# The scored context of a recurrent stage made in the last part of the mixture ahead of it

## What was changed

The 32 products of the scored context and their copies by ScalarE move out of the first block of `context_lstm` into the end of `scattered_experts` of the first mixture, where they stand in place of the 18 + 15 products of `stay_busy`; the layer norm behind them no longer runs its own `stay_busy` either. They use the banks 5, 6, 7 and 2. The scored context (32 x 257 floats in each partition) is therefore allocated before the mixture's buffers. To make it fit, the expert weights of the first mixture get two buffers in place of four, the rows fetched back share the memory of `slot_of`, the layer norm writes into `z`, and the buffers of the gates are allocated after the attention. What the LSTM computes is the same.

```diff
@@ -43,7 +43,7 @@
 DROP = 0.8
 E1 = 9
 
-FIRST_SEM, LAST_SEM = 122, 250
+FIRST_SEM, LAST_SEM = 124, 250
 MOST_SEMS = 40
 FIRST = 1
 WARM_UP = 2
@@ -339,7 +339,27 @@
     def __init__(self, env, stack, ctxT, rows_done, rows_ready):
         self.env, self.ctxT = env, ctxT
         self.rows_done, self.rows_ready = rows_done, rows_ready
+        self.stack = stack
         self.rows = env.sb(stack, "projected_ctx", [P, BATCH, 2, D])
+
+    def room_for_keys(self, keys_done, keys_ready):
+        self.keys_done, self.keys_ready = keys_done, keys_ready
+        self.keys = self.env.sb(self.stack, "scored_ctxT", [P, BATCH, KEYS])
+
+    def keys_on_tensor(self, pe, banks):
+        nc = self.env.nc
+        for b in range(BATCH):
+            if b >= len(banks):
+                pe.wait_ge(self.keys_ready, b - len(banks) + 1)
+            nc.tensor.matmul(self.env.PS[:, banks[b % len(banks)], 0:KEYS], self.env.w("L2x_q"), self.ctxT[:, b, :],
+                             start=True, stop=True).then_inc(self.keys_done, 1)
+
+    def keys_on_scalar(self, act, banks):
+        nc = self.env.nc
+        for b in range(BATCH):
+            act.wait_ge(self.keys_done, b + 1)
+            nc.scalar.activation(self.keys[:, b, :], self.env.PS[:, banks[b % len(banks)], 0:KEYS], ACT.Copy, scale=0.5
+                                 ).then_inc(self.keys_ready, 1)
 
     def rows_on_tensor(self, pe, first, banks):
         nc, PS = self.env.nc, self.env.PS
@@ -1797,7 +1817,7 @@
 
 
 def scattered_experts(env, X, Y, onto, z, scale, shift, gates, gatesT, places, kept, capacity, scratch, dram, b2,
-                     n_experts, hidden, func, ahead=2):
+                     n_experts, hidden, func, products=None):
 
 
 
@@ -1813,17 +1833,19 @@
     token_rows, by_token, listed, scattered = scratch
     n_tiles = n_experts * slot_tiles
     XIN, SLOTS_OUT, HIDDEN, B2, SPARE = 0, (1, 4), (2, 3), (5, 6), 7
+    KEYS_IN = (5, 6, 7, 2)
     chosen, numbers = kept
     slots = [P, TILES, C]
     full = [P, 2 * TILES, n_experts]
     with ExitStack() as s:
-        wt = [env.sb(s, f"expert{i}", [P, cols]) for i in range(ahead)]
-        slot_of = [env.sb(s, f"slot_of{i}", slots) for i in range(2)]
+        wt = [env.sb(s, f"expert{i}", [P, cols]) for i in range(2)]
+        both_slots = env.sb(s, "slot_of", [P, 2, TILES, C])
+        slot_of = [both_slots[:, i, :, :] for i in range(2)]
         xinT = env.sb(s, "slots_inT", [P, C])
         h = env.sb(s, "hidden", [P, n_f, C])
         y = env.sb(s, "slots_out", [P, n_tiles, D])
-        back = (slot_of[0] if capacity > P else env.sb(s, "back", [P, TILES, 2 * D]))[:, :, :].rearrange(
-            "p t c -> p (t c)").rearrange("p (n t d) -> p n t d", n=2, d=D)
+        back = both_slots[:, :, :, :].rearrange("p i t c -> p (i t c)")[:, 0:2 * TILES * D].rearrange(
+            "p (n t d) -> p n t d", n=2, d=D)
         row_of_slot = env.sb(s, "row_of_slot", [P, n_tiles], mybir.dt.uint32)
         work = env.sb(s, "row_work", full)
         row_sum = env.sb(s, "row_sum", [P, 2 * TILES])
@@ -1832,18 +1854,18 @@
         names = ("b2_done", "slots_known", "rows_known", "xin_done", "xin_ready", "fc1_done", "hidden_ready", "fc2_done",
                  "y_ready", "list_read")
         S = {n: env.sem(s, n) for n in names}
-        loaded = [env.sem(s, f"expert_loaded{i}") for i in range(ahead)]
+        loaded = [env.sem(s, f"expert_loaded{i}") for i in range(2)]
         fetched = [env.sem(s, f"fetched{i}") for i in range(4)]
         norm = onto(s)
         with nc.Block() as block:
             @block.sync
             def _(sp):
-                for e in range(ahead):
+                for e in range(2):
                     sp.dma_start(wt[e][:, :], dram[e, :, :]).then_inc(loaded[e], 16)
                 for e in range(n_experts):
-                    if e + ahead < n_experts:
+                    if e + 2 < n_experts:
                         sp.wait_ge(S["fc2_done"], e + 1)
-                        sp.dma_start(wt[e % ahead][:, :], dram[e + ahead, :, :]).then_inc(loaded[e % ahead], 16)
+                        sp.dma_start(wt[e % 2][:, :], dram[e + 2, :, :]).then_inc(loaded[e % 2], 16)
                     if e == n_experts // 2 - 1:
                         sp.wait_ge(listed, 2 * TILES * LOADED)
                         sp.dma_start(row_of_slot[:, :], token_rows[0:2 * TOKENS, :].rearrange("(p c) o -> p (c o)", p=P)
@@ -1870,8 +1892,8 @@
                 stay_busy(env, 6, SPARE)
                 dispatch(0)
                 for e in range(n_experts):
-                    x, w = e % 2, e % ahead
-                    pe.wait_ge(loaded[w], (e // ahead + 1) * LOADED)
+                    x, w = e % 2, e % 2
+                    pe.wait_ge(loaded[w], (e // 2 + 1) * LOADED)
                     pe.wait_ge(S["xin_ready"], e + 1)
                     for f in range(n_f):
                         last = nc.tensor.matmul(PS[:, HIDDEN[f // 2], f % 2 * C:(f % 2 + 1) * C],
@@ -1891,10 +1913,13 @@
                             last = nc.tensor.matmul(PS[:, SLOTS_OUT[x], i * D:(i + 1) * D], h[:, f, i:C:slot_tiles],
                                                     wt[w][:, at:at + D], start=f == 0, stop=f == n_f - 1)
                     last.then_inc(S["fc2_done"], 1)
-                stay_busy(env, 18, SPARE)
-                for i in range(3):
-                    pe.wait_ge(fetched[i], LOADED)
-                    stay_busy(env, 5, SPARE)
+                if products is not None:
+                    products.keys_on_tensor(pe, KEYS_IN)
+                else:
+                    stay_busy(env, 18, SPARE)
+                    for i in range(3):
+                        pe.wait_ge(fetched[i], LOADED)
+                        stay_busy(env, 5, SPARE)
                 norm.on_tensor(pe)
 
             @block.scalar
@@ -1908,9 +1933,11 @@
                             act.wait_ge(S["fc1_done"], 2 * e + f // 2 + 1)
                         at = hidden + n_f * D + f
                         nc.scalar.activation(h[:, f, :], PS[:, HIDDEN[f // 2], f % 2 * C:(f % 2 + 1) * C], func,
-                                             bias=wt[e % ahead][:, at:at + 1])
+                                             bias=wt[e % 2][:, at:at + 1])
                     act.drain()
                     act.sem_inc(S["hidden_ready"], 1)
+                if products is not None:
+                    products.keys_on_scalar(act, KEYS_IN)
                 norm.on_scalar(act)
 
             @block.vector
@@ -2000,11 +2027,9 @@
     batch_of_row = env.c("batch_of_row")
     GATES, CTX, OUT = (0, 7), 5, 6
     TURNED, SCORES = (1, 2), (3, 4)
-    KEYS_IN = (1, 2, 6, 7)
     HALF = 4
     with ExitStack() as s:
-        keysT = env.sb(s, "scored_ctxT", [P, BATCH, KEYS])
-        rows = products.rows
+        keysT, rows = products.keys, products.rows
         lastrow = env.sb(s, "projected_ctx_last", [P, D])
         gx = env.sb(s, "gates_of_x", [P, SEQ + 1, 4, BATCH])
         w_a = env.sb(s, "w_attn", [P, 4 * P])
@@ -2030,7 +2055,7 @@
         in_half = [env.sb(s, f"row_in_half{x}", [P, 1]) for x in range(2)]
         last_prob = [env.sb(s, f"last_prob{x}", [P, 1]) for x in range(2)]
         cx = env.sb(s, "ctx_sum", [P, D])
-        names = ("weights_ready", "gx_done", "gx_ready", "keys_done", "keys_ready", "last_rows_done", "cleared",
+        names = ("weights_ready", "gx_done", "gx_ready", "last_rows_done", "cleared",
                  "gates_done", "tanh_ready", "c_ready", "tanh_c_ready", "h_ready", "h_spread", "scored",
                  "top_ready", "exped", "turned", "pT_ready", "summed", "cx_ready",
                  "out_done", "attn_ready", "outs_turned")
@@ -2067,17 +2092,11 @@
 
             @block.tensor
             def _(pe):
-                for b in range(BATCH):
-                    if b >= 4:
-                        pe.wait_ge(S["keys_ready"], b - 3)
-                    nc.tensor.matmul(PS[:, KEYS_IN[b % 4], 0:KEYS], w("q"), ctxT[:, b, :], start=True, stop=True
-                                     ).then_inc(S["keys_done"], 1)
                 pe.wait_ge(S["cleared"], 1)
                 for j in range(4):
                     last = nc.tensor.matmul(PS[32 * j:32 * j + 8, CTX, 0:D], ctxT[:, 8 * j:8 * j + 8, KEYS - 1],
                                             w("oc"), start=True, stop=True)
                 last.then_inc(S["last_rows_done"], 1)
-                pe.wait_ge(S["keys_ready"], BATCH)
                 for i in range(4):
                     for half in range(2):
                         n = 2 * i + half
@@ -2089,10 +2108,6 @@
 
             @block.scalar
             def _(act):
-                for b in range(BATCH):
-                    act.wait_ge(S["keys_done"], b + 1)
-                    nc.scalar.activation(keysT[:, b, :], PS[:, KEYS_IN[b % 4], 0:KEYS], ACT.Copy, scale=0.5
-                                         ).then_inc(S["keys_ready"], 1)
                 act.wait_ge(S["weights_ready"], 1)
```

(25 more changed lines are left out.)

## The computation

```python
# level 1, mixture: every token's two best experts, 128 slots for each expert
buf = scatter(z_by_expert)                       # (16, 128, 128)
h = gelu(einsum('ecd,edf->ecf', buf, fc1_w) + fc1_b)
y = einsum('ecf,efd->ecd', h, fc2_w) + fc2_b
x = x + hidden + gate1 * y[expert1, slot1] + gate2 * y[expert2, slot2]

# level 2, LSTM over a layer-normed x, attending to the context
for t in range(32):
    gates = [x[:, t], attn] @ w_ih.T + b_ih + h @ w_hh.T + b_hh
    i, f, g, o = split(gates)
    c = sigmoid(f) * c + sigmoid(i) * tanh(g)
    h = sigmoid(o) * tanh(c)
    scores = (h @ Wq) . context                  # scored context = context @ Wq.T, the same for every t
    ctx = softmax(scores) @ context
    attn = tanh([ctx, h] @ w_out.T + b_out)
```

## The kernel as it stood

| | |
|---|---|
| median of 3 runs | 1307.09 us (1306.38 to 1310.84) |
| the profiled execution | 1311.77 us, its span 1310.0 us |
| PE busy | 1139.3 us (87%) |
| DVE busy | 683.2 us (52%) |
| ACT busy | 460.8 us (35%) |
| POOL busy | 169.3 us (13%) |
| mean granted clock of TensorE | 0.95 of full speed |

### Profiler output for the unedited kernel

One profiled execution on the slowest core, in us unless ns is written; L12 is line 12 of the kernel. 1 busy time (PEld: TensorE's weight loads), 2 busy tenths in 40 slices (PEclk: granted clock), 3 DMA queues, 4 the chain that ended last, 5 costly groups with the idle time before them and its releaser, 6 DMA issues. The chain is left out here.

```text
span 1310.0 us, 40862 instructions
## 1 busy us (share of the span) xinstructions
PE 1139.3 (87%) x17731; PEld 805.1 (61%) x17731; DVE 683.2 (52%) x2090; ACT 460.8 (35%) x1259; POOL 169.3 (13%) x242
## 2 busy tenths in 40 slices
PE   5988886999978899889889999999887789878699
PEld 3777553787755799555555555555554569545466
DVE  3676666888867643423333333333465563346533
ACT  2444351766746344341111111111244312124233
POOL 3212101111110065000000000000001044300000
PEclk9999889999998899899999999999998889978989
DMA  9000000000000044100000000000003113200011
GB/s 375 2 2 1 1 3 1 2 2 2 2 1 3 24 139 129 34 3 3 3 3 4 4 3 3 3 4 3 3 3 92 42 38 89 69 1 2 2 40 40
DMA packets 13841, 38.60 MB, mean 29 GB/s; under 512 B 3345, under 2 KB 7441, under 8 KB 13154
## 3 DMA queue, kind: packets, MB, share of 16 engines
q1 hardware_dynamic: 11618, 33.92, 8.3%
q0 software_dynamic: 2048, 2.12, 0.5%
HBM read 31.27 MB, written 4.76 MB: 28 GB/s over the span
## 5 line engine op out<-in xcount | busy, mean ns | idle before, releaser
L2129 PE MATMUL banks<-scored_ctxT,h_spread 128*8 128x257 f32 x2048 | 123.6, 381 | 14.1 <-DVE h_spread L2252 14.1
L435 POOL TENSOR_TENSOR rstd<-var_eps,constants 128x4 f32<-128x4 f32 (+3 forms) x29 | 30.4, 1048 | 738.6 <-DVE var_eps L404 738.6
L2141 PE MATMUL banks<-projected_ctx,probsT_spread 128*8 128x128 f32 x4096 | 124.3, 273 | 0.0
L1028 ACT ACTIVATE probs<-banks,minus_top 128x257 f32<-128x257 f32 x192 | 88.8, 473 | 78.6 <-DVE minus_top L1061 78.6
L2141 PEld LDWEIGHTS banks<-projected_ctx,probsT_spread 128*8 128x8 f32 x4096 | 102.1, 90 | 19.8 <-DVE probsT_spread L2223 10.7
L2129 PEld LDWEIGHTS banks<-scored_ctxT,h_spread 128*8 128x8 f32 x2048 | 50.1, 90 | 87.2 <-DVE h_spread L2252 40.6
L249 PE MATMUL banks<-constants,same_place 128*128 128x512 bf16 x356 | 92.9, 414 | 11.9 <-DMA slot_of<-by_token_L2f_ 3.5
L2206 ACT ACTIVATE probs<-banks,minus_top 128x257 f32<-128x257 f32 x64 | 30.5, 477 | 146.8 <-DVE minus_top L2228 146.8
L972 PE MATMUL banks<-constants,probs 128*86 128x128 f32 x576 | 77.0, 275 | 4.3 <-ACT probs L1028 4.3
L1061 DVE TENSOR_REDUCE minus_top<-banks 128x2 f32<-128x514 f32 x96 | 63.3, 687 | 30.6 <-PE banks L963 30.6
L249 PEld LDWEIGHTS banks<-constants,same_place 128*128 128x128 bf16 x356 | 35.7, 105 | 57.8 <-issue 15.2
(11 more groups left out here) (350 smaller groups left out, 2241.0 us busy)
## 6 DMA issues: line engine op xcount, KB each, us to landing
expert<-L1f_experts_dram SPq DMA_DIRECT2D x16, 514.0 KB, 4.2
ctxT<-ctxT_dram SPq DMA_DIRECT2D x1, 4112.0 KB, 15.2
expert<-L2f_experts_dram SPq DMA_DIRECT2D x8, 514.0 KB, 3.6
ctx_rows<-ctx_rows_dram SPq DMA_DIRECT2D x8, 480.0 KB
weights<-weights_dram SPq DMA_DIRECT2D x1, 3809.0 KB, 23.8
expert<-L3f_experts_dram SPq DMA_DIRECT2D x8, 257.0 KB, 2.6
by_token_L1f_<-zeros SPq DMA_DIRECT2D x1, 1024.0 KB, 22.1
by_token_L2f_<-zeros SPq DMA_DIRECT2D x1, 1024.0 KB, 24.0
```

What stands on the lines that cost most here:

```text
L1028: nc.scalar.activation(probs[k % 2][:, c, 0:KEYS], PS[:, bank_of(k, c), 0:KEYS], ACT.Exp, bias=ntop[k % 2][:, c:c + 1], accum_out=total[k ...
L2129: last = nc.tensor.matmul(PS[32 * j:32 * j + 8, SCORES[x], 0:KEYS], hbd[:, j, HALF * x + i, :], keysT[:, 8 * j + HALF * x + i, :], start=i ...
L2141: last = nc.tensor.matmul(PS[32 * j:32 * j + 8, CTX, 0:D], pT[x][:, c, j, i, :], rows[:, 8 * j + HALF * x + i, c, :], start=x + i + c == 0 ...
```

## Timing with the edit

The edit hardly moved the run time (-0.35%).

| | before | changed |
|---|---|---|
| median of 20 runs | 1310.74 us (1304.35 to 1315.92) | 1305.51 us (1294.48 to 1310.28) |
| ratio, 95% interval | | 0.9965 (0.9948 to 0.9982) |
| span of the profiled execution | 1310.0 us | 1292.7 us |
| PE busy | 1139.3 us | 1113.9 us |
| mean granted clock | 0.95 | 0.96 |

The change makes the kernel faster by 0.35%, 4.6 us (2.4 to 6.8 us). Each ratio is formed over all the executions of its round and can differ a little from the quotient of the two medians. One execution of the changed kernel in a later round took 1480.4 us at a mean granted clock of 0.73, a slower state, and stands in no median or ratio here.

The account below looks back on a forecast made before the run. At the change the kernel is a chain of stages, with TensorE or ScalarE work at the LSTM's start wholly on the path. 1307.1 - 13 (earlier gates) + 2 (clock) + 3 (weight buffers) = 1299 us, range 1295 to 1303.5 us.

Parts of the forecast that it names:

- The start of the LSTM: First block of the LSTM: without the 32 copies, the gates of x start some 13 us earlier, after PSUM clearing.
- The gap in the tail: Mixture's tail, TensorE filler from 521.65 to 537.03 us: the 32 copies take 14.0 us and fit at no cost.
- The clock: Start of the LSTM: TensorE idles until the clearing is done, so the gates of x meet the low clock, 2 us.
- The two buffers: Mixture's expert weights: landings longer than 3.57 us make every second expert wait, about 1 us three or four times; 3 us.
- The level: Whole kernel: the time of 1307.1 us from which the predicted sum starts.

## Looking back

### Why the prediction was right in its mechanism and wrong in its time

**Forecast and outcome.** The forecast was 1307.1 - 13 + 2 + 3 = 1299 us, at most 1303.5 us: 13 us for the work that leaves the start of the LSTM, less 2 us for a lower clock there and 3 us for the two weight buffers. Measured were 1305.5 us. Of the 6.4 us between, 3.6 us are the level that the sum started from, about 2 us the buffers, and some 1 us stays open.

**The main cause.** The kernel is faster because the scored context no longer stands at the start of the LSTM. From the layer norm ahead of it to its last norm the LSTM takes 391.8 to 392.8 us in three traces of the changed kernel, where it took 403.6 and 403.8 us: 11.4 us less in the mean. Some 40% of that is given back by the two weight buffers. Halving the buffers alone made the kernel 0.32% slower (0.04 to 0.60%), 4.2 us; giving the changed kernel four again brought it from 1301.4 to 1296.2 us. The net by the stages is 11.4 less 4.0 to 5.2, between 6 and 7.5 us. The changed kernel was measured three times against the kernel before, with ratios of 0.9965, 0.9936 and 0.9961 (4.6, 8.4 and 5.1 us, 6.0 us in the mean).

**The start of the LSTM: right.** The prediction said that its gates of x would start 13 us earlier, bounded by the clearing of PSUM. Counted from the last `rstd` of the norm ahead, they started at 558.07 - 536.81 = 21.3 us before and 543.98 - 535.56 = 8.4 us after: 12.8 us. The two other traces of the changed kernel have the same 8.4 us.

**The gap in the tail: right.** The scored context was to fit beside the fetch of the scattered rows at no cost. From the first `rstd` of that norm to the second it is 4.38 us in both kernels, the copies end at 534.9 us, and the transposes wait for VectorE until 535.8 us. With four buffers the mixture is as short with the scored context in its tail (98.34 us) as without any (98.78 us).

**The clock: right.** The prediction took 2 us, since the gates of x would meet the low clock that the scored context used to meet. The granted clock is 0.50 from 541 to 549 us, and TensorE had no work for the 5.3 us up to 543.43 us. The 16 products take 9.61 us, and 7.19 us where filler ran ahead of them: 2.4 us. In the two other traces of the changed kernel they take 8.91 and 9.14 us, so 1.7 to 2.4 us in all. The Trainium skill, TensorE: Matmul & The Clock Gate, Part 1, has the clock at only two levels, with idle time leading to the lower; by that rule, the trace agrees, with 0.50 behind the idle 5.3 us.

**The two buffers: the term that was mis-sized.** The prediction took 3 us, from three or four waits of 1 us early in the stage. The issues of the weights in the changed kernel show 4.4, 5.2 and 4.5 us over an undisturbed pace of 3.57 us an expert, in six or seven waits, the longest 1.6 us, and some of them late in the stage. The whole mixture says the same: 103.55 us in the mean of the three traces, against 98.34 and 98.78 us in the two traces with four buffers in which it began as fast, so 5.0 us. Landings in the kernel before were faster in the second half (3.3 us from 487 to 500 us), and I took that to end the waits. What counts is each landing, not the median: the loads that are issued behind an expert landed in 3.2 to 5.3 us. The mechanism was as foreseen, an expert of 3.57 us against a load issued one expert ahead. The Trainium skill, DMA: Bandwidth & Descriptors, Anatomy of one DMA, fits 2.0 us plus the bytes at 436 GB/s, for transfers on the GpSimd path. An estimate from it for these 526,336 bytes, which SyncE issues, is 3.2 us, by which nothing would wait; it meets the shortest landing here and none of those that cost time.

**The level: the larger part of the miss.** The prediction subtracted from 1307.1 us, the median of three runs. The median of twenty, these three among them, is 1310.74 us; later rounds had 1311.02 us (29 executions) and 1304.28 us (11). With that level the predicted sum gives 1303 us, inside the range; with the buffers at 4.5 to 5 us as well it gives 1304 to 1305 us, and 1305.5 us was measured. The step that failed was to treat three runs as the kernel's level, and to give the range only the room of the terms: the single executions of the changed kernel lie between 1294.5 and 1310.3 us.

**What the executions differ by.** In code that no kernel here changes, three traces of the changed kernel spend 792.8, 804.6 and 801.3 us, while its own two stages vary by 1.5 us and 1.0 us. The mean granted clock in them is 0.960, 0.948 and 0.950, so the short one had the high clock. The start of the experts shows it in one stretch: from 455 to 465 us the granted clock was 0.56 in the kernel before and 0.83 in the kernel without any scored context, whose code is the same there, and the mixture took 100.6 and 98.8 us. The Trainium skill, TensorE: Matmul & The Clock Gate, Part 1, says that how many products of one kernel run at the low clock differs from run to run; by that rule, the traces agree: the same 16 products took 9.61, 8.91 and 9.14 us in three traces of one kernel.

**What stays open.** Whether a microsecond or two is given back in later stages in every execution. The traces show no sign of it for the changed kernel: from the LSTM's last norm to the end its three traces take 364.3, 370.8 and 369.8 us (granted clock 0.92, 0.89 and 0.89), and the two with the scored context in its old place 369.6 and 369.9 us (0.90). Without any scored context it is 371.9 us (0.89). Two of the three ratios of the changed kernel, and the one without any scored context (0.9948, 0.9907 to 0.9989), lie lower in gain than the traces' local terms; the one with four buffers (0.9914, 0.9871 to 0.9957) does not. The intervals hold both readings, and a trace of one execution can't separate 2 us from a spread of 12 us in the rest.

### What to carry to other kernels

When buffers are cut to make room, compare the load's landing with the time of the stages it is issued ahead, and take the spread of the landings and not their median: at 3.57 us an expert, loads of 514 KB landing in 3.2 to 5.3 us cost 4 to 5 us over 14 experts with two buffers, and nothing with four. The Trainium skill, DMA: Bandwidth & Descriptors, Rules for kernel authors, advises to issue early and wait late; the trace agrees, with waits of up to 1.6 us in the changed kernel, where a load was issued one expert ahead, and none with four buffers. A change worth half a per cent is judged by stages between the same landmarks of several traces, since single executions of one kernel differ by more than it is worth.

### What the runs showed that I had not expected

Products of filler run to hold the clock are themselves slow when it has already fallen: 14 of them took 5.74 us at the start of the LSTM, 0.41 us each, where 18 of the same products took 4.05 us, 0.23 us each, at a granted clock of 1.00 in the kernel before. So they outlasted the 3.4 us that they were to cover. And the landings of the weights issued behind an expert were hardly different with two buffers (medians 3.6 to 3.8 us over five traces, the slowest 5.3 us) and with four (3.6 to 4.0 us over three traces, the slowest 4.9 us); the waits came from the shorter lead.
